# Selective scan, two layers: scans re-timed, GpSimd given one tile of every other state's product in layer 2, and a ring of four B parts there

**Trace summary.** How to read it: one execution, slowest core, us unless ns; L and a number is a source line. 1 busy time by engine, 2 the same in 40 slices (tenths; PEclk the granted TensorE clock), 3 DMA queues, 4 the chain that set the end, 5 groups by cost and what they waited for, 6 DMA issues and landing times. The chain is left out here.

```text
span 30639.7 us, 217449 instructions
## 1 busy us (share of the span) xinstructions
PE 24095.3 (79%) x57214; PEld 9165.7 (30%) x57214; DVE 26756.3 (87%) x22439; ACT 16129.4 (53%) x26407; POOL 24333.7 (79%) x10344
## 2 busy tenths in 40 slices
PE   8777777777777777777777777775699888888877
PEld 3222222222222222222222222222244322222222
DVE  8899999999999999999999999995411599999984
ACT  2455555555555555555555555553222455555552
POOL 1699999999999999999999999994100466666652
PEclk9899999999999999999999999998899999999998
DMA  6433333333333333333333333335522444444455
GB/s 208 172 132 134 132 133 134 132 134 130 134 134 133 133 132 133 134 133 133 133 132 134 134 132 134 132 133 199 176 74 74 142 166 165 166 166 167 166 172 184
DMA packets 1141977, 4379.93 MB, mean 143 GB/s; under 512 B 251344, under 2 KB 289248, under 8 KB 775392
## 3 DMA queue, kind: packets, MB, share of 16 engines
q1 hardware_dynamic: 1034832, 4016.81, 36.0%
q10 hardware_dynamic: 105904, 349.22, 3.2%
HBM read 3706.94 MB, written 658.64 MB: 142 GB/s over the span
## 5 line engine op out<-in xcount | busy, mean ns | idle before, releaser
L794 POOL TENSOR_TENSOR s_dbu<-s_du,s_b_sb 128x1536 f32<-128x1536 f32 (+1 forms) x5634 | 19172.1, 3404 | 1463.7 <-DVE s_h L856 1437.5
L856 DVE TENSOR_TENSOR_SCAN s_h<-s_dA,s_state,s_dbu 128x512 f32<-128x512 f32 x15296 | 18641.1, 1264 | 621.8 <-ACT s_dA L721 615.5
L721 ACT ACTIVATE s_dA<-s_delta,s_negA 128x512 f32<-128x512 f32 x15360 | 10325.9, 685 | 6095.6 <-DVE s_h L856 6080.2
L596 PE MATMUL s_y_ps<-s_hc,s_ident 128*128 128x512 f32 x22528 | 10818.9, 603 | 0.6 <-DVE s_hc L866 0.5
L866 DVE TENSOR_TENSOR s_hc<-s_h,s_c_ps 128x1024 f32<-128x1024 f32 x5632 | 6721.1, 1193 | 251.3 <-issue 229.3
L803 POOL TENSOR_TENSOR s_hc_pool<-s_h,s_c_sb 128x512 f32<-128x512 f32 x4096 | 6675.4, 1630 | 1.1 <-DVE s_h L856 0.8
L586 PE MATMUL s_c_ps<-s_bc,s_sel 96*128 96x512 bf16 x7168 | 2556.1, 392 | 4957.8 <-DVE s_hc L866 4953.3
L596 PEld LDWEIGHTS s_y_ps<-s_hc,s_ident 128*128 128x128 f32 x22528 | 4389.9, 195 | 3497.6 <-issue 3189.0
L604 PE MATMUL s_y_ps<-s_hc_pool,s_ident 128*128 128x512 f32 x8192 | 4223.5, 597 | 0.0
L586 PEld LDWEIGHTS s_c_ps<-s_bc,s_sel 96*128 96x128 bf16 x7168 | 574.9, 97 | 8719.2 <-DVE s_hc L866 8191.2
L811 POOL TENSOR_TENSOR s_du<-s_delta,s_u 128x1536 f32<-128x1536 f32 (+1 forms) x450 | 1219.5, 2710 | 2431.5 <-ACT s_delta L708 2380.6
(11 more groups left out here) (142 smaller groups left out, 13767.1 us busy)
## 6 DMA issues: line engine op xcount, KB each, us to landing
s_b_sb<-rows SPq DMA_DIRECT2D x1794, 1024.0 KB, 4.7
s_c_sb<-rows SPq DMA_DIRECT2D x1024, 1024.0 KB, 6.2
s_u<-U SPq DMA_DIRECT2D x257, 768.0 KB
Y<-s_yo ACTq DMA_DIRECT2D x256, 768.0 KB, 3.3
m_y<-Y SPq DMA_DIRECT2D x192, 1024.0 KB, 7.5
s_u<-U SPq DMA_DIRECT2D x193, 256.0 KB
U<-f_row SPq DMA_DIRECT2D x24, 2048.0 KB, 17.3
U<-f_col SPq DMA_DIRECT2D x24, 2048.0 KB, 7.1
```

Source lines behind the costliest of these rows:

```text
L596: last = pe.matmul(y_ps[:, t, :], ident[:, :], hc[:, s % 2, j, :], start=False, stop=s == NS - 1 and j // nd == ng - 1)
L721: act.activation(dA[:, n % DECAYS, :], delta[g % 2][:, t, :], ACT.Exp, scale=negA[g % 2][:, a:a + 1]).then_inc(dA_ready, 1)
L794: pool.tensor_tensor(dbu[:, s % AHEAD, :, :], a, b, ALU.mult).then_inc(dbu_ready, 1)
L856: dve.tensor_tensor_scan(h[:, s % (2 * GROUP), j, :], dA[:, (n * J + j) % DECAYS, :], dbu[:, s % AHEAD, j, :], initial, ALU.mult, ALU.add) ...
```

**Timings so far.**

| what | value |
|---|---|
| median of 3 runs | 30645.63 us (30641.72 to 30652.83) |
| the profiled execution's own time | 30641.48 us |
| its span | 30639.7 us |
| VectorE busy | 26756.3 us (87%) |
| GpSimd busy | 24333.7 us (79%) |
| TensorE busy | 24095.3 us (79%) |
| ScalarE busy | 16129.4 us (53%) |
| VectorE, GpSimd, TensorE busy, 25000 to 30000 us (mostly layer 2's scan) | 4637.43, 3287.17, 4043.44 us of 5000 |
| DMA share and rate in that stretch | 0.47, 167 GB/s |

**Task.**

```python
def step(h, inp):
    dt_t, B_t, C_t, x_t = inp
    dA = jnp.exp(dt_t[..., None] * A)
    h = dA * h + (dt_t * x_t)[..., None] * B_t[:, None, :]
    y = jnp.einsum('bds,bs->bd', h, C_t)
    return (h, y)
```

**Change tried.** In layer 2 GpSimd takes the second tile's product of steps 0, 2, 4 and 6 (`SHARE`), whose C rows come by one more broadcast for each unit; VectorE and TensorE's C broadcast do one tile in those steps. Layer 2 holds four B parts instead of two, and the sync queue stores the next unit's rows first and loads the inputs of the unit after that ahead of its last two B parts. In both layers the preparation is at other steps: `dt` comes ahead of `rest`, and ScalarE takes a result at a later step than that at which TensorE makes it.

```diff
-    SHARE = tuple(range(NS)) if nd > 1 else ()
+    SHARE = tuple(range(NS)) if nd > 1 else (0, 2, 4, 6)
...
+    B_RING = 2 if nd > 1 else 4
     C_PARTS = NSH // ROWS_IN
-    C_STEP = ng
+    C_STEP = ng * (SHARE[1] - SHARE[0])
...
-    at = (dict(xproj=0, take=2, mid=3, low=4, dt=(5, 6, 7), soft=8, scale_ident=10, du=13, evacuate_pool=3, store=5)
-          if nd > 1 else
-          dict(xproj=0, take=1, mid=2, low=3, dt=(4,), soft=5, scale_ident=6, du=7, store=3))
+    on_pe = (dict(xproj=0, dt=(3, 4, 5), mid=8, low=10) if nd > 1 else
+             dict(xproj=0, dt=(2,), mid=4, low=5))
+    on_act = (dict(evacuate=1, take=2, evacuate_pool=4, dt=(4, 5, 6), store=6, soft=7, scale_ident=8, mid=9, low=11)
+              if nd > 1 else
+              dict(evacuate=2, take=2, soft=4, store=4, scale_ident=5, mid=6, low=7))
+    on_pool = dict(du=11 if nd > 1 else 7)
...
-        b_sb = sb("b_sb", [128, 2 * STEPS_IN, ng, T])
+        b_sb = sb("b_sb", [128, B_RING * STEPS_IN, ng, T])
...
-                wait(eng, dbu_ready, g * NS + (part - 1) * STEPS_IN)
+                wait(eng, dbu_ready, g * NS + (part + 1 - B_RING) * STEPS_IN)
...
                 else:
-                    broadcast_b(g, 2)
-                    broadcast_b(g, 3)
                     store_rows(g + 1)
                     broadcast_b(g + 1, 0)
-                    if g + 1 < units:
+                    if more:
                         broadcast_b(g + 1, 1)
+                        broadcast_c(g + 1, 0)
+                        load(g + 2)
+                        broadcast_b(g + 1, 2)
+                        broadcast_b(g + 1, 3)
...
             def rest(g, part):
 
                 pe.wait_ge(bc_ready, g * 3 + 1 + part)
+                pe.wait_ge(delta_ready, g + 1)
...
             def dt(g, t):
 
-                pe.wait_ge(bc_ready, g * 3 + 3)
+                pe.wait_ge(xd_ready, g + 1)
+                pe.wait_ge(bc_ready, g * 3 + 1)
...
             def evacuate(g):
                 act.wait_ge(summed, (g + 1) * NS)
+                if nd == 1:
+                    act.wait_ge(summed_pool, (g + 1) * NSH)
```

More of the change, by code:

```diff
@@ L446, in scan_phase @@
         xd_ready, rows_stored = sem("xd_ready"), sem("rows_stored")
-        b_in = [sem(f"b_in{p}") for p in range(2)]
+        b_in = [sem(f"b_in{p}") for p in range(B_RING)]
         c_in = [sem(f"c_in{p}") for p in range(2)]
@@ L488, in store_rows @@
                 eng.wait_ge(xd_ready, g + 1)
+                for p in range(B_RING):
+                    wait(eng, b_in[p], (g - 1) * (16 * PARTS_IN // B_RING))
                 for p in range(2):
-                    wait(eng, b_in[p], (g - 1) * (16 * PARTS_IN // 2))
                     wait(eng, c_in[p], ((g - 1) * C_PARTS + 1 - p) // 2 * 16)
@@ L496, in broadcast_b @@
                 eng.wait_ge(rows_stored, (g + 1) * 16)
-                wait(eng, dbu_ready, g * NS + (part - 1) * STEPS_IN)
-                slots = slice(part % 2 * STEPS_IN, (part % 2 + 1) * STEPS_IN)
+                wait(eng, dbu_ready, g * NS + (part + 1 - B_RING) * STEPS_IN)
+                slot = part % B_RING
+                slots = slice(slot * STEPS_IN, (slot + 1) * STEPS_IN)
                 rows = rows_dram[g % 2, part * ROWS_IN:(part + 1) * ROWS_IN, :]
                 eng.dma_start(b_sb[:, slots, :, :].rearrange("p s r j -> p (s r) j"),
-                              rows.unsqueeze(0).broadcast_to([128, ROWS_IN, T])).then_inc(b_in[part % 2], 16)
+                              rows.unsqueeze(0).broadcast_to([128, ROWS_IN, T])).then_inc(b_in[slot], 16)
             def broadcast_c(g, part):
@@ L514, in _ @@
             store_rows(0)
[L515 to L518, removed]
+            for part in range(B_RING):
+                broadcast_b(0, part)
+            broadcast_c(0, 0)
+            load(1)
             for g in range(units):
-                load(g + 1)
+                more = g + 1 < units
                 if nd > 1:
@@ L548, in xproj @@
                 pe.wait_ge(loaded[q], loads_of(g))
-                wait(pe, delta_ready, g)
+                wait(pe, bc_ready, g * 3)
                 for t in range(nd):
@@ L596, in state_sum @@
                     last = pe.matmul(y_ps[:, t, :], ident[:, :], hc[:, s % 2, j, :],
-                                     start=False, stop=s == NS - 1 and j // nd == ng - 1)
+                                     start=False, stop=nd > 1 and s == NS - 1)
                 last.then_inc(summed, 1)
@@ L608, in unit @@
                 for s in range(NS):
-                    if s == at["xproj"]:
+                    if s == on_pe["xproj"]:
                         xproj(g + 1)
-                    if s == at["mid"]:
+                    if s in on_pe["dt"]:
+                        dt(g + 1, on_pe["dt"].index(s))
+                    if s == on_pe["mid"]:
                         rest(g + 1, 0)
-                    if s == at["low"]:
+                    if s == on_pe["low"]:
                         rest(g + 1, 1)
-                    for t in range(nd):
-                        if s == at["dt"][t]:
-                            dt(g + 1, t)
                     c_broadcast(g, s)
@@ L635, in _ @@
             xproj(0)
+            for t in range(nd):
+                dt(0, t)
             for part in range(2):
                 rest(0, part)
-            for t in range(nd):
-                dt(0, t)
             for g in range(units):
@@ L744, in unit @@
                         decay(g, s, j)
-                    if s == 1 and g:
+                    if s == on_act["evacuate"] and g:
                         evacuate(g - 1)
-                    if nd > 1 and s == at["evacuate_pool"] and g:
+                    if nd > 1 and s == on_act["evacuate_pool"] and g:
                         evacuate_pool(g - 1)
-                    if s == at["take"]:
+                    if s == on_act["take"]:
                         take_xproj(g + 1)
-                    if s == at["mid"]:
+                    if nd > 1 and s in on_act["dt"]:
+                        take_dt(g + 1, on_act["dt"].index(s))
+                    if s == on_act["soft"]:
+                        softplus(g + 1)
+                    if s == on_act["scale_ident"]:
+                        scale_ident(g + 1)
+                    if s == on_act["mid"]:
                         take_rest(g + 1, 0)
-                    if s == at["low"]:
+                    if s == on_act["low"]:
                         take_rest(g + 1, 1)
[L755 to L761, removed]
+                    if s == on_act["store"] and g:
                         store(g - 1)
@@ L765, in _ @@
             take_xproj(0)
-            for part in range(2):
-                take_rest(0, part)
             if nd > 1:
@@ L772, in _ @@
             scale_ident(0)
+            for part in range(2):
+                take_rest(0, part)
             for g in range(units):
@@ L787, in input_of @@
                 part = s // STEPS_IN
-                pool.wait_ge(b_in[part % 2], g * (16 * PARTS_IN // 2) + (part // 2 + 1) * 16)
+                pool.wait_ge(b_in[part % B_RING], ((g * PARTS_IN + part) // B_RING + 1) * 16)
                 if s == 0:
@@ L791, in input_of @@
                 wait(pool, scanned, (n - AHEAD + 1) * J)
-                a, b = du[g % 2][:, :, :], b_sb[:, s % (2 * STEPS_IN), :, :]
+                a, b = du[g % 2][:, :, :], b_sb[:, s % (B_RING * STEPS_IN), :, :]
                 a, b = (a, b.broadcast_to([128, nd, T])) if ng == 1 else (a.broadcast_to([128, ng, T]), b)
@@ L819, in unit @@
                     input_of(g + s // NS, s % NS)
-                    if s == at["du"]:
+                    if s == on_pool["du"]:
                         take_du(g + 1)
@@ L850, in scan @@
                         dve.wait_ge(hc_ready, n - 2 * GROUP + 1)
-                        wait(dve, hcp_ready, pool_products_to(n - 2 * GROUP))
+                        dve.wait_ge(hcp_ready, pool_products_to(n - 2 * GROUP))
                     if s % GROUP == 0:
```

**Estimate beforehand.** The prediction took VectorE to bound layer 2 and GpSimd layer 1. Layer 2's unit falls from 29.3 to 26.3 us; 3.0 us x 192 units is 570 us, so 30,645 - 570 = about 30,080 us, range 29,960 to 30,270.

**Effect.**

| | before | after |
|---|---|---|
| median | 30647.66 us (4 runs) | 29962.12 us (29952.22 to 29970.1, 4 runs) |
| profiled execution's span | 30639.7 us | 29960.2 us |

What follows compares the result with a forecast made beforehand.

Steps and rivals of the forecast that it cites:

- Half a product saves 0.53 us, 2.1 us a unit: Layer 2, VectorE: halving four 1193 ns product instructions saves some 0.53 us each, 2.1 us per unit, all on the path.
- GpSimd stays off the path in layer 2 at 24.6 us a unit: Layer 2: with four more 512-wide products GpSimd needs 24.6 us per unit, narrowly below VectorE's 27.2 us.
- The rival: Layer 2: GpSimd's recorded lengths are its cost, 29.6 us per unit, making it pacer; about 30,710 us; chance of slower 0.03.
- 0.9 of VectorE's 1.1 us of waits for decays come back: Layer 2: new step numbers let ScalarE take finished results, returning 0.9 of VectorE's 1.1 us idle per unit.
- The two savings: Layer 2, per unit: 2.1 us from GpSimd's share plus 0.9 us from the new step numbers, summed to 3.0 us.
- The larger B ring and the earlier loads free nothing: Layer 2: the larger B ring and earlier loads free nothing that the rows show VectorE waiting for; no saving counted.
- Layer 1 gains nothing because GpSimd paces it: Layer 1: GpSimd runs without a gap at 77.2 us per unit, so new step numbers bring at most some tens of us.

**Why the prediction was right, and which steps were off.**

The main cause: in layer 2 VectorE was and is the limit. GpSimd took half of VectorE's product in four of a unit's eight steps, which takes 2.1 us a unit off VectorE, and the new step numbers took away its waits for decays, 1.4 us a unit. The unit fell from 29.3 to 25.8 us, and 3.5 us in 192 units are the 673 us that layer 2's scan lost. The forecast was 570 us in all, and 685 us were measured: the mechanism was right, one term was too small, and the time lay 2 us inside the range's lower end.

- **Half a product saves 0.53 us, 2.1 us a unit: right.** The scan pairs start 3.48 us apart around a product of two tiles and 2.95 us apart around one of one tile.
- **GpSimd stays off the path in layer 2 at 24.6 us a unit: right, with 1.1 us to spare.** With the share it still waits 32 us in 820 us for scans, and VectorE waits for nothing. The rival, a kernel paced by GpSimd at 30,710 us, took the lengths recorded for it in layer 1 (2.39 us for a product) as its cost; in layer 2 they were 1.27 us. The distance from start to start was the right measure. The Trainium skill, GPSIMD Engine Reference, section Elementwise — side-by-side cycle accounting, puts GpSimd's two-input fp32 `tensor_tensor` at about 2.6 cycles per element, which at its 1.2 GHz would be 2.2 ns, an estimate; the trace agrees, with (3.39 - 1.23) us / 1024 = 2.1 ns from the start distances in layer 1.
- **0.9 of VectorE's 1.1 us of waits for decays come back: the term was too small.** The 1.1 us counted only the idle recorded ahead of a scan. The unit of 29.3 us less eight steps of 3.48 us leaves 1.4 us, as a scan behind a wait also loses about 0.1 us of overlap with the instruction before (a wait of 0.54 us put off the next step by 0.64 us). With the step numbers alone the kernel took 30,364 us, 284 us less, 1.5 us a unit. These 0.5 us in 192 units are about 100 of the missing 118 us.
- **The two savings were summed as if each stood alone: wrong as a reading, though the sum came out.** With GpSimd's share alone, at the old step numbers, the kernel took 30,831 us, 183 us slower than before. Steps became shorter while ScalarE still stood up to 5.4 us in single waits for TensorE, and VectorE's waits for decays grew from 31.6 us to 114.6 us in 820 us. Two things are in that growth. The waits alone made a unit 29.2 us, as long as before, and ate the whole saving. In 108 of 191 units TensorE's granted clock also fell ahead of such a wait (0.63 instead of 1.00 in a stretch of 4.6 us) and made the unit 1.7 us longer, which is 184 us, all of the loss. With the share and the step numbers, but a ring of two B parts, the kernel took 30,196 us: the step numbers are worth 284 us without the share and 635 us with it, part of which is the clock that they kept up. The forecast came near because the change has both.
- **"The larger B ring and the earlier loads free nothing": wrong for the ring, and there are no earlier loads.** With a ring of two B parts and all else as changed the kernel took 30,196 us, 234 us more: the ring is worth 1.2 us a unit. The five input loads of a unit come at the same place in the queue's order before and after, so the rewritten loop brings nothing by itself. The prediction looked for a wait of VectorE in the kernel before, and there is none to see. With the share, a unit is shorter and its queue has one broadcast of 1 MB more, and with two slots the loads, behind B parts that wait for GpSimd, were late for the x projection. The ring thus frees nothing that was lost before; it keeps the share from losing it. With two slots and the loads moved ahead of the next unit's rows the kernel took 29,941 us, level with the change, so it is the late loads that cost, and not a lack of B rows. The Trainium skill, DMA: Bandwidth & Descriptors, section Anatomy of one DMA — SWDGE (gpsimd) path, says that DMA engines do not wait on semaphores, and that a wait happens on the issuing sequencer before dispatch. The runs agree: with two slots the sync engine's queue waited 466.5 us in 820 us for GpSimd, with four 53.4 us, and the loads left 8.3 us behind the store of the rows with two slots (26016.2 to 26024.5 us) and 3.6 us behind it with four (26004.5 to 26008.0 us).
- **Layer 1 gains nothing because GpSimd paces it: right.** Its scan took 19,795 us before and 19,789 us after, although VectorE's waits for decays fell there from 403 to 248 us: they came back under another name, since the idle ahead of its products for which the trace names no releaser rose from 229 to 407 us. With two thirds of one GpSimd instruction per unit left out (2.2 us), the changed kernel fell by 436 us and the kernel before by 383 us.

Left open: why TensorE's granted clock fell in some units and not in others that look alike is not shown, nor how much of the 234 us goes through the clock (0.97 with the ring of two, 1.00 with four, from 25500 to 26320 us). The share at the old step numbers with the loads moved ahead was not tried, so how much of that kernel's loss was late loads is not separated. Its trace has only 15 us of such waits in 27 units, beside 258 us of ScalarE's waits for TensorE.

**What to carry to other kernels.**

Give work away from the limiting engine only after checking that the engines which feed it in program order have room in the shorter step: a consumer should take a result one step after its producer makes it, not in the same one. On a DMA queue whose issues wait in program order, put small loads that need only old buffers ahead of large transfers that wait for new ones, or give those transfers slots enough not to wait. When a wait grows by more than the work around it explains, look at TensorE's granted clock in that stretch. And read a tightly packed engine by the distance of its starts: waits of another engine beside it are worth nothing until that pace is broken.

**What the runs showed of the hardware.**

TensorE's granted clock fell behind its waits. In the kernel with two B parts and the loads last it was 1.00 before the x projection's wait at 26006 to 26009 us, and then:

```profile
26002.00:26008.00 6.00, 4.33 (x11) 1.56 (x11) 6.00 (x6) 2.66 (x5) 6.00 (x4) 1.00 0.96 181
26008.90:26012.00 3.10, 3.02 (x5) 1.36 (x6) 2.81 (x4) 0.69 (x1) 1.95 (x3) 0.62 0.89 373
26012.00:26014.00 2.00, 2.00 (x5) 0.74 (x4) 2.00 (x2) 0.00 (x0) 2.00 (x2) 0.74 0.57 225
26014.00:26020.00 6.00, 5.61 (x15) 2.06 (x14) 4.77 (x5) 5.29 (x11) 4.58 (x3) 1.00 0.28 57
```

(length, busy us and count of TensorE, its weight loads, VectorE, ScalarE and GpSimd, then granted clock, DMA share, GB/s.) A `y_ps` matmul took 592 ns at the full 2.4 GHz and up to 1061 ns at the lower level of 1.2 GHz, so a wait of a few microseconds cost TensorE more than itself. The changed kernel held 1.00 from 24500 to 28500 us; the one with the share alone had a mean of 0.93 there.

GpSimd's recorded gaps can't prove that it is the limit: in the cut layer 1, where VectorE sets the pace and GpSimd's starts sum to 75.1 us of 75.6, it still shows 0.0 us of idle. Only the cut showed the pacer.

An issue on the sync queue took 0.33 to 0.70 us in the changed kernel and 0.69 to 1.91 us when the five loads stood right behind the B and C broadcasts.
